# A mixture-of-experts kernel whose last expert writes the output itself instead of adding to the accumulator

## The diff under test

`load_codes(7)` is followed at once by the copy of `acc_dram` to the output, so the copy holds the sums of seven experts. POOL clears an SBUF tile `held`, gathers into it (three indirect DMAs) the rows of `acc_dram` that the eighth expert's codes name, waits for the copy, and then scatters each finished part into the output with an indirect DMA without an add. These DMAs have a bounds check, which drops the row numbers of unused slots. DVE waits for all three gathers before the eighth expert's first part, and computes `down * weight + held` in one instruction where it computed `down * weight`. In the rounds that don't run here, POOL adds the eighth expert's parts to `acc_dram` afterwards and the copy is done again.

```diff
@@ -371,6 +372,7 @@
                 if e + 1 < E:
                     load_rows(e + 1, main_rows(e + 1))
                 load_codes(e, main_rows(e))
+            sp.dma_start(out, acc_dram[0:TOK, :]).then_inc(S["out_done"], 16)
 
...
-            rest_rounds(sp, serve, prepare_rest, lambda: sp.wait_ge(S["added"], 48 * E * ROUNDS))
-            sp.wait_ge(S["added"], 48 * E)
-            sp.dma_start(out, acc_dram[0:TOK, :]).then_inc(S["out_done"], 16)
+            def copy_again():
+                sp.wait_ge(S["added"], 48 * E * ROUNDS)
+                sp.wait_ge(S["last_out"], 48)
+                sp.dma_start(out, acc_dram[0:TOK, :]).then_inc(S["out_done"], 16)
+                sp.wait_ge(S["out_done"], 32)
+
+            rest_rounds(sp, serve, prepare_rest, copy_again)
             sp.wait_ge(S["out_done"], 16)
+            sp.wait_ge(S["last_out"], 48)
 
 
         @block.gpsimd
@@ -516,15 +523,39 @@
                         out=acc_dram, out_offset=bass.IndirectOffsetOnAxis(ap=cg[0:many, m, 0:1], axis=0),
                         in_=ys[0:many, m, :], in_offset=None, compute_op=ALU.add).then_inc(S["added"], 16)
 
-            for e in range(E):
+            for e in range(E - 1):
                 arrive(pool, "added", 48, e)
                 add_rows(e)
+
+            last = E - 1
+            nc.gpsimd.memset(held, 0.0).then_inc(S["held_clear"], 1)
+            pool.wait_ge(S["held_clear"], 1)
+            arrive(pool, "added", 48, last)
+            arrive(pool, "cg_in", 32, last, 32)
+            for m in ORDER:
+                many = SLOTS[m][1]
+                nc.gpsimd.indirect_dma_start(
+                    out=held[0:many, m, :], out_offset=None, in_=acc_dram[0:TOK, :],
+                    in_offset=bass.IndirectOffsetOnAxis(ap=cg[0:many, m, 0:1], axis=0),
+                    bounds_check=TOK - 1, oob_is_err=False).then_inc(S["held_in"], 16)
+            pool.wait_ge(S["out_done"], 16)
+            for i, m in enumerate(ORDER):
+                many = SLOTS[m][1]
+                arrive(pool, "ys_done", 3, last, i + 1)
+                nc.gpsimd.indirect_dma_start(
+                    out=out, out_offset=bass.IndirectOffsetOnAxis(ap=cg[0:many, m, 0:1], axis=0),
+                    in_=ys[0:many, m, :], in_offset=None, bounds_check=TOK - 1, oob_is_err=False).then_inc(S["last_out"], 16)
 
...
@@ -909,6 +940,20 @@
                 V.tensor_tensor(hid[rows, b, :], sil[rows, b % 2, :], up_psum(b, b > 0)[rows, :],
                                 ALU.mult).then_inc(S["hid_done"], 1)
 
+            def move_y_held(n):
+
+                dve.wait_ge(S["held_in"], 48)
+                for i, m in enumerate(ORDER):
+                    many = SLOTS[m][1]
+                    arrive(dve, "dn_done", 3, n, i + 1)
+                    weight = cg[0:many, m, 1:2].bitcast(F32)
+                    for g in range(4 if m == 2 else 1):
+                        cols = slice(g * QL, (g + 1) * QL) if m == 2 else slice(0, L)
+                        y = ps_y[m][32 * g:32 * g + 32, 0:QL] if m == 2 else ps_y[m]
+                        ins = V.scalar_tensor_tensor(out=ys[0:many, m, cols], in0=y, scalar=weight,
+                                                     in1=held[0:many, m, cols], op0=ALU.mult, op1=ALU.add)
+                    ins.then_inc(S["ys_done"], 1)
+
             def move_y(n):
 
                 arrive(dve, "cg_in", 32, n, 32)
@@ -931,7 +976,8 @@
                     up_block(e, b)
                 if e + 1 < E:
                     move_xT(e + 1)
-                move_y(e)
+                    move_y(e)
+            move_y_held(E - 1)
 
             def serve(p, e):
                 move_xT((p, e))
```

More of the change, by code:

```diff
@@ L159, in build @@
         ys = work_a[:, 768:1536].rearrange("p (m d) -> p m d", m=3)
+        held = work_a[:, 3264:4032].rearrange("p (m d) -> p m d", m=3)
         xT = work_a[:, 1536:1536 + 2 * CAP].rearrange("p (k m) -> p k m", k=2)
@@ L209, in build @@
                  "rest_turn zero_set rows_clear rest_clear rows_out codes_out total_done most_done tail_zero "
-                 "xg_in cg_in xT_done xTs_done up_done sil_done hid_done dn_done ys_done added").split()
+                 "xg_in cg_in xT_done xTs_done up_done sil_done hid_done dn_done ys_done held_clear held_in last_out added").split()
         S = {n: sem(n) for n in names}
@@ L527, in send_again @@
             def send_again():
+                for m in ORDER:
+                    many = SLOTS[m][1]
+                    nc.gpsimd.indirect_dma_start(
+                        out=acc_dram, out_offset=bass.IndirectOffsetOnAxis(ap=cg[0:many, m, 0:1], axis=0),
+                        in_=ys[0:many, m, :], in_offset=None).then_inc(S["added"], 16)
                 pool.wait_ge(S["rest_clear"], 16 * E)
```

## What the kernel has to compute

```python
def _ffn(xt, gate_w, w1, w2, w3):               # xt: 1024 x 256, 8 experts of width 704
    scores = xt @ gate_w.T
    top_w, top_idx = jax.lax.top_k(scores, 2)
    top_w = softmax(top_w)
    combine = zeros((T, 8)).at[arange(T)[:, None], top_idx].add(top_w)
    y = zeros_like(xt)
    for e in range(8):
        h = silu(xt @ w1[e].T) * (xt @ w3[e].T)
        y = y + combine[:, e:e + 1] * (h @ w2[e].T)
    return y

x = x + tanh(g_xattn) * cross_attention(layernorm(x), ctx, Wq, bq, Wk, bk, Wv, bv)   # 8 heads
x = x + tanh(g_ffn) * _ffn(layernorm(x), gate_w, w1, w2, w3)
return x
```

## The kernel as it stood

| | us |
|---|---|
| Time, median of 3 runs (lowest to highest) | 370.23 (368.8 to 370.44) |
| Time of the profiled execution | 370.83 |
| Its span | 369.0 |
| PE busy in the span | 318.7 (86%) |
| DVE busy | 202.8 (55%) |
| ACT busy | 144.8 (39%) |
| POOL busy | 106.5 (29%) |

### Profiler output for the unedited kernel

The page is one execution under the profiler, slowest core; times in us unless marked ns, Lnnn a source line. Parts: engine busy times, 40 slices in busy tenths (PEclk is TensorE's granted clock), DMA queues, the critical chain, the costliest instruction groups (busy, mean ns, idle before and its releaser), DMA issues. The chain is left out here.

```text
span 369.0 us, 6801 instructions
## 1 busy us (share of the span) xinstructions
PE 318.7 (86%) x2428; PEld 252.1 (68%) x2428; DVE 202.8 (55%) x572; ACT 144.8 (39%) x272; POOL 106.5 (29%) x177
## 2 busy tenths in 40 slices
PE   3568999999999999999743199999999999999980
PEld 2257787887777887876522167878788887878760
DVE  3858888888888888988435014232324232323220
ACT  2417777767677676765623001111111101010200
POOL 6010000404043150736664710404131313223130
PEclk9769999999999999999975569999999999999996
DMA  6457757645455454411271211213131313120215
GB/s 217 159 169 214 219 165 239 177 109 156 144 159 178 111 178 141 122 32 30 34 299 54 61 33 34 32 34 32 34 32 35 32 36 31 37 30 5 30 21 134
DMA packets 26137, 36.79 MB, mean 100 GB/s; under 512 B 7008, under 2 KB 21344, under 8 KB 26080
## 3 DMA queue, kind: packets, MB, share of 16 engines
q1 hardware_dynamic: 22128, 31.80, 29.3%
q0 software_dynamic: 3968, 4.48, 7.6%
HBM read 24.18 MB, written 9.00 MB: 90 GB/s over the span
## 5 line engine op out<-in xcount | busy, mean ns | idle before, releaser
L720 DVE TENSOR_REDUCE mraw<-bank 128x2 f32<-128x512 f32 x128 | 84.0, 674 | 7.7 <-PE bank L957 7.2
L957 PE MATMUL bank<-kz,qs 128*128 128x256 f32 x256 | 60.0, 329 | 9.5 <-DMA kz<-ks 6.1
L515 POOL DMA_INDIRECT acc_dram<-work_a,cg x24 | 35.7, 1489 | 110.7 <-DVE work_a L924 72.9
L583 ACT ACTIVATE work_a<-ps_st 128x1024 f32<-128x1024 f32 x64 | 63.0, 1024 | 4.3 <-PE ps_st L966 4.3
L957 PEld LDWEIGHTS bank<-kz,qs 128*128 128x128 f32 x256 | 40.9, 195 | 18.8 <-issue 4.0
L1138 PE MATMUL ps_st<-work_a,w_sb 128*128 128x288 f32 x192 | 52.4, 418 | 0.0
L1138 PEld LDWEIGHTS ps_st<-work_a,w_sb 128*128 128x128 f32 x192 | 37.8, 197 | 10.7
L1138 PE MATMUL bank<-work_a,w_sb 128*128 128x288 f32 x160 | 43.9, 415 | 0.9 <-DVE work_a L901 0.9
L966 PE MATMUL ps_st<-q,kz 128*128 128x256 f32 x256 | 37.8, 290 | 0.0
L973 PE MATMUL ps_x<-work_a,work_b 128*32 128x256 f32 x512 | 37.0, 388 | 0.6 <-issue 0.6
L1138 PEld LDWEIGHTS bank<-work_a,w_sb 128*128 128x128 f32 x160 | 31.1, 195 | 9.2 <-DVE work_a L901 1.0
(11 more groups left out here) (146 smaller groups left out, 454.6 us busy)
## 6 DMA issues: line engine op xcount, KB each, us to landing
w_sb<-in_wts SPq DMA_DIRECT2D x28, 544.0 KB, 4.2
kz<-ks SPq DMA_DIRECT2D x128, 32.0 KB, 2.3
xs_dram<-zero SPq DMA_DIRECT2D x8, 288.0 KB, 3.4
w_sb<-in_wts SPq DMA_DIRECT2D x1, 2176.0 KB, 11.9
work_a<-xs_dram SPq DMA_DIRECT2D x8, 256.0 KB, 2.7
acc_dram<-x_sb SPq DMA_DIRECT2D x8, 128.0 KB, 3.5
x_sb<-in_xin SPq DMA_DIRECT2D x1, 896.0 KB, 6.9
cx_sb<-in_ctx SPq DMA_DIRECT2D x1, 896.0 KB, 5.9
```

Source lines behind the costliest of these rows:

```text
L515: nc.gpsimd.indirect_dma_start(out=acc_dram, out_offset=bass.IndirectOffsetOnAxis(ap=cg[0:many, m, 0:1], axis=0), in_=ys[0:many, m, :], in ...
L583: nc.scalar.activation(es[:, c % 2, 2 * pair:2 * pair + 2, :, :].rearrange("p h k q -> p (h k q)"), ps_st[:, 2 * pair:2 * pair + 2, :].rea ...
L720: V.tensor_reduce(mraw[:, v % 2, h, :], turn_bank(v, h)[:].rearrange("p (k f) -> p k f", k=2), AX, ALU.max).then_inc(S["max_done"], 1)
L957: ins = mm(turn_bank(v, h)[:, qc * L:(qc + 1) * L], lhsT=qs[:, v % 4, qc * P:(qc + 1) * P], rhs=kz[:, v % 4, h, :], start=True, stop=True)
```

## A guess before measuring

The prediction took a serial tail to end the kernel: PE's third down part, DVE, POOL's add, then the copy. Removing the copy (-5.6) and waiting for gathers (+1.1) gave -4.5 us, so 365.7 us, range 363.8 to 368.4.

## Measured

Change in run time: -0.3%.

| | before | changed |
|---|---|---|
| Median of 22 runs each, us | 369.99 | 368.79 |
| Ratio (95% interval) | | 0.997 (0.9958 to 0.9982) |
| Span of the profiled execution, us | 369.0 | 367.1 |

The interval is a gain of 0.7 to 1.6 us; the point is 1.2 us. The forecast was a gain of 4.5 us.

A forecast was written before the change was run, and what follows sets the result against it.

The forecast's parts named there:

- copy of the accumulator to the output: End of the kernel: issued behind the load of the codes, the copy leaves the serial tail, alone worth 5.6 us.
- DVE's wait for the three gathers: Eighth expert's first part: DVE begins at 355.4, frees the bank at 356.6; third down part starts 1.1 us later.
- copy done: Copy to the output, issued at about 346.5, is done by about 352 us, while PE still computes.
- third gather issued: POOL's idle gap: three issues at an add's 1.33 to 1.56 us, 0.3 us between, put the third at 351.5.
- third gather landed, DVE begins the first part: Eighth expert: third gather lands 3.9 us after issue, at 355.4, and DVE begins the first part then.
- third PE group begins: Third down part on PE starts some 1.1 us later than 355.60, at 356.7.
- last scatter issued: POOL in the tail: last scatter issued at about 360.25, everything behind the third down part moving with it.
- last scatter landed: Tail: last scatter, issued at about 360.25, lands at 364.1.
- end of the span, from that landing: Close of the kernel: the span ends 0.4 us after the last scatter lands.
- The feared doubling by the bounds check: POOL's gathers and scatters: holding POOL for twice 1.56 us would end the time at about 371.8 us, slower.
- 3.9 was taken from the last add: Third gather: from issue to landing it takes the 3.9 us of the last add.
- the tail then ends with the landing of the last scatter: End of the kernel: with the copy gone, the last scatter's landing at 364.1 ends the tail.

## Review

### Why the prediction was wrong: the end passed to POOL's drain, and the last scatter came late

The prediction moved the copy of the accumulator to the output, 5.6 us, out of the tail, added 1.1 us for DVE's wait for the three gathers, which holds back PE's third down part (the third PE group below), let the execution end with the landing of the last scatter, and so came to -4.5 us. Measured were -1.2 us (ratio 0.997, interval 0.9958 to 0.9982), outside its range.

**Main cause.** The copy had hidden a second tail. POOL's closing drain (the DRAIN instruction in the block that ends the kernel) ends about 5 us after POOL's last instruction, and in all six kernels profiled the span ended 0.2 us behind the latest drain of any engine. In the kernel before, POOL's drain was over at 365.3 us, under a copy that held the end of the span until 369.0. Taking the copy away could therefore give at most 3.5 us (369.0 less 365.3 and the 0.2 us behind it), and only if POOL's last instruction came no later than before. But POOL's last DMA was issued 2.3 us later, and the drain was 0.2 us longer, so the drain's end moved back by 2.5 us. That leaves 3.5 - 2.5 = 1.0 us in the two profiled executions; the medians give 1.2.

Three variants of the changed kernel show this. With SP's plain stores in place of POOL's last scatters, which takes POOL out of the tail and leaves the last expert's rows at fixed places of the output, the kernel took 364.8 us beside 370.4 of the kernel before, 1.3% less than the changed kernel relative to the kernel before. With a transfer of 1.8 us put behind the landing of the last scatter, the time did not rise (ratio 0.9952): the landing has slack. With 2.5 us of clears put on POOL behind the last scatter, the time rose by about 1.5 us and POOL's drain ended 5.0 us after the landing instead of 2.5: the drain has no slack.

**Step by step**, times of the changed kernel with 0.98 us added, so that both profiled executions load the last codes at the same moment:

| step | forecast | measured |
|---|---|---|
| copy done | about 352 | 352.1 |
| third gather issued | 351.5 | 351.3 |
| third gather landed, DVE begins the first part | 355.4 | 356.0 |
| third PE group begins | 356.7 | 357.2 |
| last scatter issued | 360.25 | 361.4 |
| last scatter landed | 364.1 | 365.4 |
| end of the span, from that landing | 0.4 | 2.7 |

The same path in all six kernels, in us from the last load of codes in the profiled execution; the last column is the median against that of the kernel before:

| kernel | third PE group | last scatter or add issued | end of span | time |
|---|---|---|---|---|
| before | 9.6 | 13.1 | 23.0 | |
| changed | 11.2 | 15.4 | 22.1 | -1.2 |
| changed, with a transfer behind the landing | 10.5 | 14.7 | 21.0 | -1.7 |
| changed, with plain stores by SP | 10.6 | | 17.5 | -5.6 |
| changed, with a wait for each gather | 9.6 | 13.7 | 20.0 | -2.8 |
| changed, with clears behind the last scatter | 10.9 | 15.0 | 23.6 | +0.6 |

- The removal of the copy from the tail was right. The issue of the third gather came out right, 351.3 for 351.5, by two errors that cancel: the first gather began 0.9 us behind the landing of the codes (landed at about 347.7, begun at 348.6), and the gathers held POOL for 1.0 to 1.1 us each, not for the 1.33 to 1.56 of an add. The feared doubling by the bounds check did not happen.
- The gather took 4.7 us from the third issue to landing in this execution, where 3.9 was taken from the last add, and PE's third group was held back by 1.6 us instead of 1.1. In the three variants that keep the one wait for all gathers it took 4.0 to 4.3 us, and the group was held back by 0.95 to 1.3 us, so the forecast of 1.1 was about right. With a wait for each gather alone, nothing was held back: the kernel took 367.6 us, 2.0 us less than the changed kernel (about 0.9 to 3.1 by the two intervals), and the path to the last scatter was 1.0 to 1.7 us shorter than with the one wait.
- The last scatter lost another 0.5 us that no step of the forecast had. Before, the last add began 0.28 us after DVE had finished, at 358.87; now the last scatter began 0.80 us after DVE had finished (at 359.63 in its own times). POOL's DMA before it had ended in both kernels by then (358.35 and 359.36), so it is not what held POOL. The rows stand below.
- The step that failed is the last: "the tail then ends with the landing of the last scatter". Of the 3.6 us that the profiled execution missed (landing 1.3 late, end 2.3 later behind it), 2.3 are this step, and 1.3 are the later scatter. The forecast had no term for the closing drains at all. Without POOL's drain on the path, the later scatter alone would have left a gain of about 3.2 us (an estimate, 4.5 - 1.3).

The rows of that 0.5 us, first of the kernel before:

```profile
356.79 1.56 POOL L515 DMA_INDIRECT acc_dram<-work_a,cg  x1 [0.30 <-issue]
358.39 0.48 DVE L921 TENSOR_SCALAR work_a<-ps_qk,cg 128x256 f32<-128x256 f32 x1 [2.11 <-PE ps_qk L1156]
359.15 1.56 POOL L515 DMA_INDIRECT acc_dram<-work_a,cg  x1 [0.80 <-DVE work_a L921]
```

Then of the changed kernel, in its own times:

```profile
358.33 1.03 POOL L545 DMA_INDIRECT out<-work_a,cg  x1 [0.30 <-issue]
359.15 0.48 DVE L953 SCALAR_TENSOR_TENSOR work_a<-ps_qk,cg,work_a 128x256 f32<-128x256 f32 x1 [2.44 <-PE ps_qk L1202]
360.43 0.99 POOL L545 DMA_INDIRECT out<-work_a,cg  x1 [1.07 <-DVE work_a L953]
```

```profile
L545 POOLq MOVE  x3: 29/29/29, 356.3 to 359.7; - x3
```

Each scatter of the changed kernel has a MOVE of its own on POOL's queue, the last at 359.7, and the last scatter's row begins 0.8 us behind it. The adds of before have no such row. That the MOVE is the reason was not tested.

The Trainium skill, page "VectorE: DVE Perf Modes", section "The DRAIN you can't avoid", gives about 12 ns on all five engines for the drains that the runtime puts ahead of and behind a kernel. The drains here stand on a line of the kernel itself (line 91), and that figure is no guide to them: SP's took 13 ns in the kernel before and the changed one, those of DVE, ACT and PE 57 to 78 ns, and POOL's 5,120 and 5,365 ns. The Trainium skill, page "Perfetto Trace Analysis", section "DMA Instruction — SWDGE (GPSIMD)", says that the profiler ends the row of a DMA issued by GpSimd when its descriptors are generated, and not when the data has moved. The trace agrees that the row's end is not the transfer's: the last scatter's row ends at 361.42 us, and SP saw it landed at 364.4.

Left open: what POOL does in these 5 us. The runs show that it isn't a wait for the last scatter to land, and that the close is about as long behind clears (4.9 us) as behind an indirect DMA (4.6 to 5.4); a kernel without any indirect DMA was not tried.

### What to carry to other kernels

Before a transfer is taken off the end, look at what every other engine does in its shadow: the row of each engine's closing drain is in the trace of before, and the latest of them sets the most that can be gained. Price a move by where that second-latest engine will end after it, and keep POOL's last instruction well ahead of the end (about 5 us here), with the last store on another engine where the place of the rows allows a plain store. The next limit here is DVE: with plain stores by SP, its drain, 3.3 us behind its last arithmetic instruction, was the last. Where one wait gathers several transfers, and the first consumer needs only the first, a semaphore for each gives back the difference (1.0 to 1.7 us on the path here).

### What the runs showed of the hardware

- From the end of POOL's last instruction to the end of its closing drain it took 4.6 us in the kernel before, 5.4 in the changed one, and 4.9 to 5.4 in the four variants, whether that instruction was an indirect add, a scatter, a gather or a clear. When the last DMA landed made little difference to it: 4.6 us where that was 2.3 us ahead of the drain's end, 4.9 us where it was 5.0 us ahead.
- DVE's closing drain took some 60 ns, but it came 3.3 to 3.7 us after DVE's last arithmetic instruction in all six kernels.
- The last expert's three indirect DMAs that add to DRAM held POOL for 1.33 to 1.56 us each; gathers and scatters without an add, of the same rows and with a bounds check, for 0.92 to 1.08 us.
- The last indirect DMA began 0.28 us after DVE's last arithmetic instruction had ended where it was an add, and 0.80 us after it where it was a scatter with a bounds check.
